# A gated cross-attention kernel: another order around the first queries, and half the identity products in the first batch

### What is the reference?

```python
x = x + tanh(g_xattn[0]) * L0_xattn(layernorm(x), ctx, ctx, mask)
x = x + tanh(g_ffn[0])   * L0_ffn(layernorm(x), w_gate, w_up, w_down)
#   L0_ffn: o = act_qdq(gate * up)      16-bit integers times one scale
#           return o @ lpbq_dequant(w_down).T
x = x + tanh(g_xattn[1]) * L1_xattn(layernorm(x), ctx, ctx, Wq, bq, Wk, bk, ...)
#   L1_xattn: Q = heads(q @ Wq.T + bq); K, V likewise
#             softmax(Q K.T) V, then @ Wo.T + bo
x = x + tanh(g_ffn[1])   * L1_ffn(layernorm(x), ...)
```

### What was edited?

On VectorE the first residual and the first query's normalisation stand ahead of the fourth split of the integers, and the last split stands behind the second query's low half. ScalarE's list places the first query and computes its high half between the last two roundings. The first query is stored in two parts, the two copies of the high half as soon as ScalarE has written it, and the low half after; its stores stand ahead of the first read of the keys. In the first batch's attention an identity product stands ahead of every second maximum product.

```diff
--- before.py
+++ after.py
@@ -336,25 +336,29 @@
                     sp.dma_start(QS[row:row + 2, b % 3], MT[96 + eo:128:2, :]).then_inc(s_("rows_in"), 16)
 
             def store_queries(b):
-                sp.wait_ge(s_("q_parts"), b + 1)
-                for row, buf in enumerate((KH, KL, KH)):
+                for row, buf in ((0, KH), (2, KH), (1, KL)):
+                    if row == 0:
+                        sp.wait_ge(s_("qh_ready"), b + 1)
+                    if row == 1:
+                        sp.wait_ge(s_("q_parts"), b + 1)
                     for g in range(DC):
                         sp.dma_start(scr(q_dram, row, g)[:, ds(b * S, S)], buf[:, b, g]).then_inc(s_("q_out"), 16)
 
             def first_queries(b):
-                store_queries(b)
                 sp.wait_ge(s_("q_out"), 96 * (b + 1))
                 load_queries(b, b)
 
             sp.wait_ge(s_("k_out"), 96)
+            store_queries(0)
             sp.wait_ge(s_("stacks_clear"), 1)
             load_keys(0, 0)
             first_queries(0)
             for b in range(1, 3):
                 sp.wait_ge(s_("stacks_clear"), b + 1)
                 load_keys(b, b)
-            first_queries(1)
-            first_queries(2)
+            for b in range(1, 3):
+                store_queries(b)
+                first_queries(b)
             store_queries(3)
             store_queries(4)
             load_rows(0)
@@ -875,25 +879,27 @@
                 for n in range(at, at + FIRST_MAXIMA[b][part]):
                     maxima(0, n, 2)
 
-            for b in range(4):
+            for b in range(3):
                 o_parts(b)
             residual(0)
+            query_norm(0)
+            o_parts(3)
+            residual(1)
             o_parts(4)
-            query_norm(0)
-            residual(1)
+            query_norm(1)
             o_parts(5)
-            query_norm(1)
             residual(2)
+            query_low(0)
+            query_norm(2)
             o_parts(6)
             vc.step(dve.memset(MN[:, :, :], 0.0))
             dve.sem_inc(s_("sm_free"), 2)
-            query_norm(2)
-            query_low(0)
             residual(3)
-            o_parts(7)
             for b in range(4, B):
                 query_norm(b - 1)
                 query_low(b - 3)
+                if b == 4:
+                    o_parts(7)
                 first_maxima(b, 0)
                 residual(b)
                 first_maxima(b, 1)
@@ -1287,23 +1293,25 @@
                 v = VX[:, :].rearrange("p z c h v -> p (z c h) v")[:, :, DK:DK + 1]
                 act.activation(v, ones[:, 0:3 * QT * HEADS].unsqueeze(2), ACT.Copy).then_inc(s_("values_clear"), 1)
 
-            for b in range(B - 1):
+            for b in range(B - 2):
                 round_o(b)
             place_query(0)
+            round_o(B - 2)
+            query_high(0)
             round_o(B - 1)
             act.wait_ge(s_("oi_ready"), B)
+            place_query(1)
             clear_stack(0)
-            query_high(0)
-            place_query(1)
+            query_high(1)
+            place_query(2)
             clear_stack(1)
-            query_high(1)
+            query_high(2)
             clear_stack(2)
-            place_query(2)
-            query_high(2)
+            place_query(3)
+            query_high(3)
             clear_values()
-            for b in range(3, B - 3):
-                place_query(b)
-                query_high(b)
+            place_query(4)
+            query_high(4)
             place_query(B - 3)
             place_query(B - 2)
             query_high(B - 3)
@@ -1749,7 +1757,7 @@
                     ahead, n = divmod(unit, HEADS)
                     if n == 0:
                         pe.wait_ge(s_(f"stack_in{ahead % 3}"), 64 * (ahead // 3 + 1))
-                    smax(ahead, n, awake=1 if b == 0 else 0)
+                    smax(ahead, n, awake=1 if b == 0 and n % 2 == 0 else 0)
 
             def pbody(b):
 
```

### Where does the old version spend its time?

One profiled execution on the slowest core, in us unless ns is written; L12 is line 12 of the kernel. 1 busy time (PEld: TensorE's weight loads), 2 busy tenths in 40 slices (PEclk: granted clock), 3 DMA queues, 4 the chain that ended last, 5 costly groups with the idle time before them and its releaser, 6 DMA issues.

```text
span 458.2 us, 7972 instructions
## 1 busy us (share of the span) xinstructions
PE 404.3 (88%) x2958; PEld 244.2 (53%) x2958; DVE 361.3 (79%) x742; ACT 310.1 (68%) x480; POOL 157.7 (34%) x147
## 2 busy tenths in 40 slices
PE   2999899879999939988897989999999989869974
PEld 2889688645544413444795754354454544433343
DVE  2779967765887997997885886889999963477987
ACT  4756578696748895895584255578778788439970
POOL 2111099730004787561343340611101100005726
PEclk9999999999999987989998999999999999999998
DMA  7930100625100000000028511423444000000005
GB/s 250 348 117 20 47 0 2 208 68 157 34 2 1 0 0 1 0 1 0 1 71 138 138 57 49 91 43 48 71 72 71 4 3 2 0 1 0 2 0 184
DMA packets 39110, 26.40 MB, mean 58 GB/s; under 512 B 3232, under 2 KB 38432, under 8 KB 38944
## 3 DMA queue, kind: packets, MB, share of 16 engines
q1 hardware_dynamic: 38496, 25.90, 21.9%
q10 hardware_dynamic: 576, 0.00, 0.1%
HBM read 17.37 MB, written 8.39 MB: 56 GB/s over the span
## 4 chain that ended last, share of the span: by engine, by line
PE 49%; DVE 30%; ACT 9%; issue 6%; DMA 3%; POOL 2%; SPq 1%; DVEq 0%; ACTq 0%; POOLq 0%
PE PS L1544 15%; DVE GU L864 5%; PE PS L1621 3%; PE PS L1742 3%; PE PS L1659 3%; PE PS L1715 3%; PE PS L1480 3%; PE PS L1453 3%; PE PS L1435 3%; PE PS L1702 2%; PE PS L1407 2%; DVE gmx L1016 2%; PE PS L1467 2%; PE PS L1474 2%; DVE GU L1009 1%
## 5 line engine op out<-in xcount | busy, mean ns | idle before, releaser
L864 DVE TENSOR_REDUCE GU<-PS 128x2 f32<-128x512 f32 x128 | 83.2, 685 | 14.3 <-PE PS L1659 13.1
L1544 PE MATMUL PS<-KQ,W 128*128 128x512 f16 x396 | 89.8, 387 | 4.4 <-ACT GU L1235 3.8
L1320 ACT ACTIVATE GU<-PS 128x512 f32<-128x512 f32 x128 | 70.7, 599 | 24.7 <-PE PS L1702 24.6
L1544 PEld LDWEIGHTS PS<-KQ,W 128*128 128x128 f16 x396 | 38.9, 99 | 51.2 <-issue 4.2
L1071 ACT ACTIVATE GU<-PS 128x512 f32<-128x512 f32 (+1 forms) x80 | 44.4, 580 | 22.0 <-PE PS L1544 11.6
L1659 PE MATMUL PS<-GU 48*128 48x256 f16 x256 | 43.2, 274 | 5.2 <-DMA GU<-q_scratch 3.2
L1702 PE MATMUL PS<-GU 50*128 50x256 f16 x256 | 40.5, 273 | 0.9 <-DMA GU<-GU 0.2
L470 POOL TENSOR_TENSOR GU<-GU 128x1024 int32<-128x1024 int32 x12 | 28.0, 2358 | 32.2 <-DVE GU L767 32.2
L1621 PE MATMUL PS<-W,GU 128*128 128x256 f16 x288 | 35.0, 280 | 1.4 <-issue 1.4
L1480 PE MATMUL PS<-ident 128*128 128x512 f16 x136 | 36.2, 386 | 0.0
L1715 PE MATMUL PS<-GU 128*32 128x256 f32 x512 | 35.7, 386 | 0.2 <-ACT GU L1320 0.2
(11 more groups left out here) (214 smaller groups left out, 870.4 us busy)
## 6 DMA issues: line engine op xcount, KB each, us to landing
k_scratch<-KQ SPq DMA_DIRECT2D x6, 512.0 KB, 6.2
GU<-k_scratch SPq DMA_DIRECT2D x16, 192.0 KB, 4.0
q_scratch<-KQ SPq DMA_DIRECT2D x48, 64.0 KB, 1.8
GU<-q_scratch SPq DMA_DIRECT2D x16, 192.0 KB, 4.7
out<-H SPq DMA_DIRECT2D x16, 128.0 KB, 1.8
GU<-in_ctx SPq DMA_DIRECT2D x4, 256.0 KB, 3.6
GU<-in_mask_BxS_ik SPq DMA_DIRECT2D x1, 1024.0 KB, 7.5
ui<-in_ctx SPq DMA_DIRECT2D x4, 256.0 KB, 5.6
```

Source lines behind the costliest of these rows:

```text
L864: dve.tensor_reduce(NMX[:, :, n], bank(of).rearrange("p (c k) -> p c k", c=QT), AX.X, ALU.max, negate=True).then_inc(s_("sm_free"), 1)
L1320: act.activation(PT[:, u, e].rearrange("p c q -> p (c q)"), bank(2 + e), ACT.Exp).then_inc(s_("pt_ready"), 1)
L1544: last = mm(out_, W0[:, n, wz, d * 768 + j * P:d * 768 + j * P + P], XT[xz][:, d, TW * c:TW * c + TW], start=(e == 0 and d == 0), stop=(e ...
```

### What were the times without the change?

| | |
|---|---|
| time, median of 3 runs | 459.29 us (458.72 to 460.65) |
| time of the profiled execution | 459.99 us |
| its span in the trace | 458.2 us |
| mean granted TensorE clock | 0.977 |
| PE busy | 404.3 us (88%), 2958 products |
| DVE busy | 361.3 us (79%) |
| ACT busy | 310.1 us (68%) |
| POOL busy | 157.7 us (34%) |
| chain that ended last | PE 49%, DVE 30%, ACT 9%, issue 6%, DMA 3% |

### Faster or slower?

Change in run time: +0.64%.

The changed kernel took 462.11 us (median of 8 runs, 459.43 to 465.64) against 459.23 us (458.35 to 460.65) for the kernel before: ratio 1.0064, 95% interval 1.0040 to 1.0088. It is slower by 0.6%, where 454.6 us was forecast. The profiled execution took 463.63 us, 1.5 us above that median; its span is 461.8 us, with a mean granted clock of 0.969.

The account below looks back on a forecast made before the run. The first query's way to the first maximum product was taken to bound the kernel. From 459.3 us, 2.5 for the earlier read and 2.2 for fewer identity runs gave 454.6 us, between 451.8 and 457.8 us.

Parts of the forecast that it names:

- the earlier read: Before the first maximum product: the first query's stacked read lands about 2.5 us sooner, the forecast's first term.
- the left-out identity products: First batch's attention: 11 of 23 identity runs go, 3.5 us at most, 2.2 us counted after waits for DVE and ScalarE.
- 1.8 us of it by the stores: First query's stores: four of six go ahead of the low half, two stay behind it, saving about 4 x 0.45 = 1.8 us.
- 0.7 us by the order: DVE ahead of the first low half: one split and one normalisation move behind it, net 0.7 us, an estimate.
- TensorE is busy behind that point, so the saving is kept: The 10 us after the read's wait: PE is busy without a gap, so what is saved at 245.4 us should be kept.
- a wait of TensorE for VectorE of about 1 us: At the first maxima: the last split and a residual stand before them on DVE; PE waits about 1 us.
- a clock that might stay up: Behind the read's wait: the shorter wait may keep the clock up, 1.6 us more.
- VectorE pays back most of what the moved split gives, by waiting: DVE ahead of the first low half: waits for the first product and POOL's root take most of the gain, leaving 0.7 us.
- The strongest way to the other side: ScalarE's seventh rounding waits, stack clear and keys' read come later, PE's clock falls within the first batch: about 461.5 us.

### Why was the prediction wrong?

The forecast was 454.6 us, from 459.3 less 2.5 us for the earlier read and less 2.2 us for the left-out identity products. The kernel took 462.11 us, 2.9 us more than before.

The main cause of the outcome is the new order of the lists, above all on VectorE and ScalarE, not the store in two parts and not the thinned identity products. The order and the store in parts, with all identity products kept, took 462.32 us, ratio 1.0064, the same as the whole change. The store in parts alone took 456.38 us against 458.44 us beside it, ratio 0.9931 (0.9910 to 0.9953). The thinned identity products alone took 459.09 us, ratio 0.9990. With two pieces of the new order moved (one split of the integers on VectorE behind the fourth maximum, one clear on ScalarE to its old place) and all identity products kept, it took 458.03 us against the same 458.44 us, ratio 0.9989. The new order without the store in parts was not run, nor was the swap of SyncE's list (the first stores ahead of the first keys' read) by itself; it belongs to the order in all of these.

Point by point:

- *The first read would land about 2.5 us sooner, 1.8 us of it by the stores and 0.7 us by the order.* The sum was near: from the first down product to the first maximum product went from 30.31 to 28.01 us, and TensorE's wait for the read from 3.24 to 0.79 us. The division was not. With the store in parts alone the stretch was 27.60 us, so the new order added nothing. It did bring the 0.7 us as far as the end of the stores: counted from the first down product the last of these was issued 2.59 us sooner than before, and 1.92 us sooner with the store in parts alone. It was lost in the transfer: the queries' read took 4.9 to 5.5 us to land in place of 3.2 to 3.9 us.
- *TensorE is busy behind that point, so the saving is kept.* This step failed. The forecast named a wait of TensorE for VectorE of about 1 us there, set it against 1.6 us for a clock that might stay up, and took neither into the sum. TensorE waited 2.59 us, the clock fell behind that gap as it had behind the old one (in both kernels 18 products in 3.69 us, where 2.13 us is usual), and from the first maximum product to the first score it took 33.70 us in place of 28.27. I had asked what ended TensorE's wait before, a transfer, and had taken VectorE to be free behind it. It had been free for 2.58 us, and the new order used that up and more: its maxima began at 247.06 us in place of 245.86 although the change's stretch had started 0.39 us earlier.
- *VectorE pays back most of what the moved split gives, by waiting.* Named, but too small. Up to the end of the fifth residual VectorE fell behind by 4.25 us (247.15 against 243.29 us, with a stretch that had started 0.39 us earlier). Its rows give 0.89 us of waiting for the first down product, 0.88 and 0.89 us for GpSimd's roots, and 1.70 us by which four of its splits took longer: 1.25 us three times and 1.79 us once in place of 0.96 us. Together 4.36 us.
- *Not in the forecast at all: ScalarE's clear of the value slots moved behind the fourth query.* GpSimd's list waits for that clear ahead of the sixth root, so it sat until 258.21 us and VectorE 2.55 us for it. With the clear put back, the stretch from the first maximum product to the first score was 31.66 us in place of 33.70: 2.0 us of the 5.4 us lost there. With the split moved as well it was 29.11 us, another 2.6 us less, and the gap in TensorE was 0.26 us with the clock at 1.00 behind it. The two moves thus give back 4.6 of the 5.4 us, about 1.6 us of it because the clock no longer falls (18 products in 2.13 us in place of 3.69). The kernel before had that fall too, so this does not undo the order's whole cost: with all identity products, from the first down product to the first score, it took 61.58 us in the new order, 56.91 us with both pieces moved, and 54.25 us with the store in parts alone. Where the last 2.7 us lie stays open.
- *Eleven identity products fewer are worth 2.2 us.* The size was about right where the clock stays: the first batch, from its first score to its first head transposes, took 22.21 us in one trace with half of them, against 24.73 to 24.77 us in four with all. But in three of four traces with half of them the clock fell inside the first batch, and the stretch took 24.15, 28.31 and 28.33 us. Over 12 runs with this part alone nothing was left of it in the median; the five with a mean granted clock of 0.976 or more lie about 457.0 us, 2.3 us below the kernel before, the seven with 0.970 or less about 459.5 us. The eight runs of the changed kernel point the same way: the fastest, 459.43 us, had a mean granted clock of 0.979, the slowest, 465.64 us, one of 0.962. The forecast had that fall only inside its way to the other side and had not given it the weight of a likely case.
- *The strongest way to the other side, 461.5 us: the keys are read later, and the clock falls inside the first batch.* It came near the time, but not by its own mechanism. The keys' read did go out later, 235.78 us in place of 232.29, and 0.88 us ahead of the queries' read. In the five traces with that order the queries' read took 4.3 to 5.5 us to land, in the three with the old one 3.2 to 4.7 us, so the keys probably took back some of what the earlier stores gave; no run put them back by themselves. The main loss comes behind that read. The lower clock inside the first batch is in the trace, but the loss is there without it.

Only the profiled execution of each kernel shows the clock by stretch, so how often it falls inside the first batch stays open; with that part alone, the mean clocks suggest about half of the runs. Nor was VectorE's slower split tried by itself, with GpSimd kept away from it.

### What carries over to other kernels?

When a transfer that ends a wait is made earlier, look at every engine that takes part in the hand-over behind it: slack that the others had only because all stood waiting is not theirs to spend. Moving work in a list ahead of such a point changes what stands behind every semaphore of that list; here one clear, moved by one query on ScalarE, reached VectorE through GpSimd. A change of several parts is best timed part by part: the store in two parts alone was worth 0.5 to 0.9% by its interval, and with the order made for it the kernel lost 0.6%.

### What did the runs show of the hardware?

A split's second half on VectorE, with two inputs in on-chip memory, took 0.96 us in all eight cases of before, where none met GpSimd's conversion of a query. In the changed kernel four of the eight met it and took 1.25, 1.25, 1.25 and 1.79 us; GpSimd's own instruction took 1.75 us in place of 1.16 us beside the first three:

```profile
223.33 1.25 DVE L839 TENSOR_TENSOR GU<-H,GU 128x1536 f16<-128x1536 int16 x1
223.84 1.75 POOL L496 TENSOR_TENSOR H<-H 128x512 f16<-128x512 f32 x1
...
227.55 0.96 DVE L839 TENSOR_TENSOR GU<-H,GU 128x1536 f16<-128x1536 int16 x1
```

The Trainium skill's page "SBUF — State Buffer", section "Who interferes with whom", says that a VectorE instruction with two SBUF inputs contends with a GpSimd instruction that reads SBUF. By that rule the two hinder each other where they overlap, and these rows agree: each split is 0.29 us longer and GpSimd's instruction 0.59 us. In the fourth case GpSimd's instruction had started 0.48 us ahead of the split, which lost 0.83 us.

The clock was low in a stretch with TensorE hardly idle. In the kernel with the thinned identity products alone it was at 0.73 from 277 to 292 us, an average of its two levels of 1.2 and 2.4 GHz, with TensorE busy for 14.51 of 15 us; with all identity products, in four traces, it was 1.00 over that stretch. Ahead of the fall TensorE had been idle for 0.81 us before the first score; but the kernel with the clear and the split moved had the same 0.81 us there and kept its clock. What decides it in a given run stays open. The Trainium skill's page "TensorE: Matmul & The Clock Gate", section "What's actually happening", calls the lower level the default state, which activity releases; the identity products, which do no needed work, are activity in that sense, and the traces agree that fewer of them go with more falls: three of four with half of them, none of four with all.
